# A pair of images with 61 instead of 62 gathers for its second image, the rows left over fetched singly by SyncE and ScalarE, and a new order of the loop

## What was changed

The second image of a pair is gathered by 61 indirect DMAs (the first still by 62). This leaves 256 rows of that image to be fetched one by one instead of 128: 176 by SyncE and 80 by ScalarE, in ten pieces of eight (`e_fetch0` to `e_fetch9`) placed in ScalarE's order. A third fetched tile, `second_rows`, holds one more row of every token. The wait for the moves out of a slot goes from TensorE (`e_up`) to Pool, and Pool also waits for the second image's indices at k = 4, for which `e_take` on VectorE waited before; a wait of `b_idx0` on TensorE is gone. SyncE writes the second list earlier, and stores the first image a round later. The orders of TensorE, ScalarE and VectorE in SCHEDULE are new; START, the order of the first round, is as it was.

```diff
-GC = (62, 62)
+GC = (62, 61)
-SINGLES = 128
+SINGLES = tuple(KPT * S - c * LANES for c in GC)
+ON_ACT, ACT_BATCH = 80, 8
+ON_SP = (SINGLES[0], SINGLES[1] - ON_ACT)
+ACT_FETCHES = ON_ACT // ACT_BATCH
...
     "act": """
-        b_hnT1 b_logits b_m0 a_ck b_m1 b_m2 b_m3 e_softmax1 b_m4 z_dots7b a_xnT b_m5 z_values7a b_m6 b_m7
-        z_values7b b_m8 a_hnT b_m9 z_back1 b_m10 b_m11 a_cT b_m12 b_m13 e_dots0b e_values0a e_values0b b_m14
-        b_m15 e_dots1b e_values1a a_v b_hnT2 a_expsa b_q a_expsb a_pTa a_pTb b_k e_dots2b e_values1b b_v b_expsa
-        b_expsb b_pTa b_pTb e_values2a e_dots3b b_oT e_values2b e_dots4b e_values3a b_hnT3 b_qha b_qhb
-        e_values3b e_dots5b e_values4a e_values4b e_values5a e_back0 a_oT e_values5b e_dots6b e_values6a
-        e_values6b b_softmax0
+        b_hnT1 b_logits b_m0 a_ck b_m1 z_dots7b z_values7a z_values7b a_xnT b_m2 b_m3 z_back1 e_fetch0 b_m4 b_m5
+        b_m6 b_m7 a_hnT b_m8 b_m9 e_fetch1 e_softmax1 b_m10 e_dots0b b_m11 b_m12 a_cT b_m13 e_fetch2 e_dots1b
+        b_m14 b_m15 e_values0a e_values0b e_values1a e_values1b a_v b_hnT2 a_expsa b_q a_expsb e_dots2b b_k
+        a_pTa a_pTb e_fetch3 b_v b_expsa b_expsb e_dots3b b_pTa b_pTb e_values2a e_values2b b_oT e_values3a
+        e_values3b b_hnT3 b_qha b_qhb e_dots4b e_dots5b e_values4a e_values4b a_oT e_back0 e_fetch4 e_fetch5
+        e_fetch6 e_values5a e_fetch7 e_fetch8 e_values5b e_dots6b e_values6a e_fetch9 e_values6b b_softmax0
     "dve": """
...
-        e_dots5a e_dots5b e_values5a b_keys0a b_keys0b e_sum0 b_best0a b_best0b b_keys1a b_idx0 e_dots6a
-        e_dots6b b_keys1b b_best1a e_values6a b_best1b b_sm1_0 a_out b_sm2_0 b_kept1
+        e_values4a e_values5a b_keys0a b_keys0b b_best0a b_best0b b_keys1a e_sum0 e_dots6a e_dots6b b_idx0
+        b_keys1b e_values6a b_best1a b_best1b b_sm1_0 a_out b_sm2_0 b_kept1
...
@@ pool @@
-                    if k == 0:
-                        pool.wait_ge(idx_ready[0].sem, idx_ready[0].at(pair, 1))
-                    else:
-                        pool.wait_ge(up_mm.sem, up_mm.at(pair, k - SLOTS + 1))
+                    if k % HQ == 0:
+                        pool.wait_ge(idx_ready[k // HQ].sem, idx_ready[k // HQ].at(pair, 1))
+                        pool.sem_inc(passed_pool, 1)
+                    pool.wait_ge(up_mm.sem, up_mm.at(pair, k - SLOTS + 1))
+                    pool.sem_inc(passed_pool, 1)
+                    pool.wait_ge(moved[k % SLOTS].sem, moved[k % SLOTS].at(pair, 2 * 16 * (k // SLOTS)))
...
@@ sync, serve() @@
                 fetches(pair, 0, (0, 1))
+                if not first:
+                    move(pair - 1, NQ - 1)
+                enlist(pair, 1)
...
+                if not first:
+                    store(pair - 1, 0)
                 fetches(pair, 0, (3,))
                 move(pair, 0)
                 fetches(pair, 0, (4, 5))
                 move(pair, 1)
-                enlist(pair, 1)
...
                 move(pair, 2)
-                fetches(pair, 1, (1, 2))
+                fetches(pair, 1, (1, 2, 3))
                 move(pair, 3)
-                fetches(pair, 1, (3, 4))
+                fetches(pair, 1, (4, 5, 6))
                 move(pair, HQ)
-                fetches(pair, 1, (5, 6))
+                fetches(pair, 1, (7, 8, 9))
                 move(pair, HQ + 1)
-                fetches(pair, 1, (7,))
+                fetches(pair, 1, (10,))
...
-                store(pair, 0)
                 move(pair, HQ + 2)
...
@@ scalar @@
+            def e_fetch(part):
+                def fetch(pair):
+                    if part == 0:
+                        act.wait_ge(listed[1].sem, listed[1].at(pair, listed[1].per))
+                        act.sem_inc(passed_act, 1)
+                        act.wait_ge(up_mm.sem, up_mm.at(pair - 1, 2 * HQ))
+                        act.sem_inc(passed_act, 1)
+                    at = ON_SP[1] + part * ACT_BATCH
+                    _, rows_of = nc.values_load_multi_w_load_instructions(
+                        singles[0:1, 1, at:at + ACT_BATCH], [mybir.EngineType.Activation], min_val=0,
...
+                    for i, row in enumerate(rows_of):
+                        act.dma_start(place_of(1, at + i).bitcast(U8), row_bytes[:, bass.ds(row, ROW_BYTES)]
+                                      ).then_inc(fetched_act.sem, 16)
...
@@ vector, e_dots @@
+                        if gathers_of(k) < QK - 2:
+                            dve.sem_inc(passed_dve, 1)
+                            dve.wait_ge(fetched_act.sem, fetched_act.at(pair, fetched_act.per))
```

More of the change, by code:

```diff
@@ L101 @@
     "pe": """
[L102 to L106, removed]
@@ L107 @@
-        e_up4a b_keys1a e_up4b a_oT b_spread0 a_out e_up5a e_up5b e_up6a b_spread1 e_up6b
+        a_x b_hnT1 a_cs b_logits b_mh0 a_ck b_mh1 a_enh b_mv1 b_mh2 b_mv2 b_mh3 a_xnT z_up7a z_up7b a_h0 b_mv3
+        b_mh4 b_mv4 b_mh5 z_back1 b_mv5 a_hnT b_mh6 b_mv6 b_mh7 b_mv7 b_mh8 b_mv8 b_mh9 a_down b_mv9 b_mh10
+        b_mv10 b_mh11 b_mv11 b_mh12 a_cT b_mv12 b_mh13 a_q b_mv13 b_mh14 b_mv14 b_mh15 a_k b_mv15 b_mv16 a_v
+        e_up0a e_up0b a_scoresa a_scoresb b_hnT2 e_up1a b_q a_pTa b_k a_pTb b_v e_up1b b_scoresa b_scoresb a_pva
@@ L108 @@
+        a_pvb b_pTa b_pTb b_pva b_pvb b_oT b_out e_up2a e_up2b b_hnT3 a_oT b_qha e_up3a b_qhb e_up3b b_keys0a
+        b_keys1a b_spread0 a_out e_back0 e_up4a e_up4b e_up5a e_up5b e_up6a b_spread1 e_up6b
     """.split(),
     "act": """
-        b_hnT1 b_logits b_m0 a_ck b_m1 b_m2 b_m3 e_softmax1 b_m4 z_dots7b a_xnT b_m5 z_values7a b_m6 b_m7
-        z_values7b b_m8 a_hnT b_m9 z_back1 b_m10 b_m11 a_cT b_m12 b_m13 e_dots0b e_values0a e_values0b b_m14
-        b_m15 e_dots1b e_values1a a_v b_hnT2 a_expsa b_q a_expsb a_pTa a_pTb b_k e_dots2b e_values1b b_v b_expsa
@@ L116 @@
+        a_pTa a_pTb e_fetch3 b_v b_expsa b_expsb e_dots3b b_pTa b_pTb e_values2a e_values2b b_oT e_values3a
+        e_values3b b_hnT3 b_qha b_qhb e_dots4b e_dots5b e_values4a e_values4b a_oT e_back0 e_fetch4 e_fetch5
+        e_fetch6 e_values5a e_fetch7 e_fetch8 e_values5b e_dots6b e_values6a e_fetch9 e_values6b b_softmax0
     """.split(),
     "dve": """
-        b_norm1 a_x a_cs b_router b_m1 a_enh z_dots7a b_m2 b_m3 e_sm1_1 z_dots7b b_m4 z_values7a b_m5 e_idx1
-        a_h0 b_m6 b_m7 b_m8 a_down b_m9 z_sum1 e_take b_m10 b_m11 e_dots0a e_dots0b b_m12 e_values0a a_q
@@ L120 @@
-        e_dots1a b_m13 e_dots1b a_k b_m14 e_values1a b_m15 b_m16 b_norm2 a_mx1 e_dots2a a_mx2 e_dots2b b_mx1
-        b_mx2 a_pvb e_sm2_1 e_dots3a e_values2a e_dots3b e_dots4a b_pvb e_dots4b e_values3a b_out e_values4a
-        e_dots5a e_dots5b e_values5a b_keys0a b_keys0b e_sum0 b_best0a b_best0b b_keys1a b_idx0 e_dots6a
-        e_dots6b b_keys1b b_best1a e_values6a b_best1b b_sm1_0 a_out b_sm2_0 b_kept1
+        b_norm1 a_x a_cs z_dots7a z_dots7b z_values7a a_enh b_router b_m1 b_m2 e_idx1 a_h0 b_m3 z_sum1 b_m4 b_m5
@@ new lines @@
+        e_take e_dots0a e_sm1_1 b_m6 b_m7 b_m8 e_dots0b b_m9 a_down b_m10 b_m11 b_m12 e_dots1a e_dots1b a_q
+        e_values0a e_values1a b_m13 b_m14 a_k b_m15 b_m16 b_norm2 a_mx1 a_mx2 e_dots2a e_dots2b e_values2a
+        e_dots3a b_mx1 b_mx2 e_dots3b a_pvb e_values3a b_pvb b_out e_dots4a e_sm2_1 e_dots4b e_dots5a e_dots5b
+        e_values4a e_values5a b_keys0a b_keys0b b_best0a b_best0b b_keys1a e_sum0 e_dots6a e_dots6b b_idx0
+        b_keys1b e_values6a b_best1a b_best1b b_sm1_0 a_out b_sm2_0 b_kept1
@@ L296, in fusion_program @@
         single_rows = sb("single_rows", [S, 2, 2 * D])
-        singles_idx = sb("singles_idx", [S, 2, 2], U32)
-        singles = sb("singles", [1, 2, SINGLES], U32)
+        singles_idx = sb("singles_idx", [S, 2, 3], U32)
+        second_rows = sb("second_rows", [S, 2 * D])
+        singles = sb("singles", [1, 2, max(SINGLES)], U32)
         last_list = sb("last_list", [1, 2, QK], U32)
@@ L324, in row_of, with place_of @@
                 return ring[0:S, k % SLOTS, r, :]
-            return moved_rows[:, j, :] if r == QK - 1 else single_rows[:, j, :]
+            return (second_rows, single_rows[:, j, :], moved_rows[:, j, :])[r - QK]
+        def place_of(j, i):
+            rest = S - 2 * GC[j]
+            if i < S:
+                return single_rows[i:i + 1, j, :]
+            i -= S
+            if i < rest:
+                return moved_rows[2 * GC[j] + i:2 * GC[j] + i + 1, j, :]
+            return second_rows[i - rest:i - rest + 1, :]
         HID_BANKS, QH_BANKS = (2, 5), (5, 2, 3, 5)
@@ L335, in fusion_program @@
         mask_sb = signal("mask_sb", 0)
-        passed_pool, passed_pe, passed_dve, passed_sp = (
-            ctx.enter_context(nc.semaphore("passed_" + e)) for e in ("pool", "pe", "dve", "sp"))
+        passed_pool, passed_pe, passed_dve, passed_sp, passed_act = (
+            ctx.enter_context(nc.semaphore("passed_" + e)) for e in ("pool", "pe", "dve", "sp", "act"))
         patches_in = signal("patches_in", 16)
@@ L403, in fusion_program @@
```

(75 more changed lines are left out.)

## The program it belongs to

```
indices = take_along_axis(all_idx, best_pos)      # tokens x 8 heads x 8
w_down, w_up = w_down_embed[indices], w_up_embed[indices]
x    = gelu(einsum('nd,nhkd->nhk', q_tok, w_down))
vals = x * softmax(best_s)
out  = einsum('nhk,nhkd->nd', vals, w_up)
h    = h + out
```

## The kernel as it stood

| | before |
|---|---|
| time, median of 3 (lowest, highest) | 2661.94 us (2661.82, 2663.32) |
| profiled execution: its time, its span | 2663.03 us, 2661.2 us |
| Pool busy | 1877.0 us, 71%, 1984 gathers |
| VectorE busy | 1861.2 us, 70% |
| TensorE busy, matmul | 1713.3 us, 64% |
| ScalarE busy | 1118.4 us, 42% |
| mean granted clock of TensorE | 0.77 |
| share of Pool's gathers (L449) and of "issue" in the chain that ended last | 45% and 22% |

### One profiled run, no edit

How to read it: one execution, slowest core, us unless ns; L and a number is a source line. 1 busy time by engine, 2 the same in 40 slices (tenths; PEclk the granted TensorE clock), 3 DMA queues, 4 the chain that set the end, 5 groups by cost and what they waited for, 6 DMA issues and landing times.

```text
span 2661.2 us, 54277 instructions
## 1 busy us (share of the span) xinstructions
PE 1713.3 (64%) x10784; PEld 1425.6 (54%) x10784; DVE 1861.2 (70%) x10734; ACT 1118.4 (42%) x3503; POOL 1877.0 (71%) x1988
## 2 busy tenths in 40 slices
PE   6948586684847768485766848576685847765312
PEld 4737565574646646464655737465464646654202
DVE  3567876768777676877777687776768777774722
ACT  1304435262543626254362625436262633634313
POOL 0037777777777777777777777777777777777776
PEclk8859687786968778696887878688786968776555
DMA  3014343434334343433434343343434333333333
GB/s 127 1 46 115 112 115 110 115 110 116 110 110 115 110 116 110 116 110 111 115 110 115 109 116 111 111 115 109 115 110 116 110 111 110 110 110 110 110 110 98
DMA packets 126578, 286.38 MB, mean 108 GB/s; under 512 B 45448, under 2 KB 60008, under 8 KB 126056
## 3 DMA queue, kind: packets, MB, share of 16 engines
q0 software_dynamic: 95232, 260.17, 34.2%
q1 hardware_dynamic: 30936, 23.46, 3.0%
q10 hardware_dynamic: 144, 0.39, 0.1%
HBM read 277.74 MB, written 2.06 MB: 105 GB/s over the span
## 4 chain that ended last, share of the span: by engine, by line
POOL 45%; issue 22%; DVE 20%; PE 9%; ACT 1%; DMA 1%; DVEq 1%; POOLq 0%; ACTq 0%; SPq 0%
POOL s_ring L449 45%; PE ps L610 8%; DVE s_ring L1477 3%; DVE s_i L1333 3%; DVE s_h L1292 2%; DVE s_s L1322 2%; DVE s_bpos L1355 1%; PE ps L899 1%; DMA s_ring<-rows,s_idx 1%; DVE s_best L1350 1%; DVE s_stats L1150 1%; ACT s_prob L1002 1%; PE ps L615 1%; DVE s_picked L1385 1%; DVE s_rs L1163 0%
## 5 line engine op out<-in xcount | busy, mean ns | idle before, releaser
L449 POOL DMA_INDIRECT s_ring<-rows,s_idx x1984 | 1876.8, 946 | 774.2 <-issue 598.7
L1083 ACT ACTIVATE s_ring<-s_ring,s_val 126x128 f32<-126x128 f32 x1970 | 597.8, 403 | 180.5 <-DVE s_val L1500 178.3
L1477 DVE CUSTOM_DVE_ANT_0 s_ring<-s_ring,ps 126x128 f32<-126x128 f32 x1970 | 426.7, 280 | 281.4 <-DMA s_ring<-rows,s_idx 224.6
L899 PE MATMUL ps<-s_w_tok,s_ring 126*128 126x126 f32 x1970 | 349.0, 340 | 340.3 <-ACT s_ring L1083 323.9
L899 PEld LDWEIGHTS ps<-s_w_tok,s_ring 126*128 126x128 f32 x1970 | 300.2, 181 | 368.2 <-ACT s_ring L1083 332.7
L610 PE MATMUL ps<-s_w_moe,s_hidT 128*126 128x128 f32 x2048 | 293.5, 290 | 71.5 <-DVEq L1298 54.5
L610 PEld LDWEIGHTS ps<-s_w_moe,s_hidT 128*126 128x126 f32 x2048 | 275.4, 202 | 110.1 <-ACT s_hidT L1037 64.8
L1292 DVE SCALAR_TENSOR_TENSOR s_h<-ps,s_wmoe,s_h 126x128 f32<-126x128 f32 x1024 | 287.5, 343 | 65.7 <-PE ps L610 39.0
L610 PE MATMUL ps<-s_hnTB,s_w_moe 128*128 128x252 f32 x1024 | 297.0, 418 | 0.0
L1037 ACT ACTIVATE s_hidT<-ps 128x504 f32<-128x504 f32 x256 | 148.0, 583 | 274.0 <-PE ps L610 274.0
L610 PEld LDWEIGHTS ps<-s_hnTB,s_w_moe 128*128 128x128 f32 x1024 | 192.7, 209 | 26.0 <-issue 10.3
(11 more groups left out here) (175 smaller groups left out, 2522.3 us busy)
## 6 DMA issues: line engine op xcount, KB each, us to landing
s_single_rows<-rows SPq DMA_DIRECT2D x4032, 1.0 KB
s_ring<-rows,s_idx POOLq DMA_INDIRECT x1984, 2.7
s_patches<-patches SPq DMA_DIRECT2D x16, 294.0 KB
s_w_moe<-pack_moe SPq DMA_DIRECT2D x1, 4128.0 KB, 16.2
s_moved_rows<-s_ring SPq DMA_DIRECT2D x192, 16.0 KB
out<-s_y SPq DMA_DIRECT2D x32, 63.0 KB
s_moved_rows<-rows SPq DMA_DIRECT2D x92, 1.0 KB
s_h<-txt SPq DMA_DIRECT2D x16, 77.0 KB
```

What stands on the lines that cost most here:

```text
L449: pool.indirect_dma_start(ring[:, k % SLOTS, r, :], None, rows, bass.IndirectOffsetOnAxis(ap=idx[:, k // HQ, col:col + 1], axis=0),).then_ ...
L899: last = pe.matmul(ps[0:D, 7, j * S:(j + 1) * S], row_of(k, r)[:, D:2 * D], ident[0:S, 0:S], start=k % HQ == 0 and r == 0, stop=k % HQ == ...
L1083: last = act.activation(row, row, ACT.Copy, scale=val[:, k % 2, r:r + 1])
L1477: dve.tensor_tensor_reduce(out=row, in0=row, in1=qcur[:, k // HQ, :], scale=1.0, scalar=0.0, op0=ALU.mult, op1=ALU.add, accum_out=xd[:, b, ...
```

## Timing with the edit

The edit saved 0.64% of the run time.

| | before | after |
|---|---|---|
| time, median of 6 (lowest, highest) | 2662.85 us (2661.82, 2667.22) | 2644.79 us (2644.01, 2649.58) |
| ratio after / before | | 0.9936, 95% interval 0.9926 to 0.9947 |
| span of the profiled execution | 2661.2 us | 2642.2 us |
| Pool: gathers, busy | 1984, 1877.0 us | 1968, 1861.2 us |
| ScalarE busy | 1118.4 us | 1125.2 us |

The kernel is faster by 0.64%, or 18.1 us by the medians.

The account below looks back on a forecast made before the run. Pool was taken to bound the kernel, with one gather every 1.25 us: 2661.9 us less 20.0 us for 16 gathers plus 1 us of added waits gives 2643 us, range 2639 to 2654 us.

Parts of the forecast that it names:

- 20.0 us: On Pool: one gather fewer in each of 16 pairs, at 1.251 us each, all of it on the path while Pool stays fed.
- Pool's added waits: On Pool: some nine more waits a pair, put at 1 us in all.
- The head and the end: Before Pool's first gather (START is the same) and the 10.7 us behind its last: both should stay as they were.
- SyncE has room for 48 more fetches a pair: On SyncE: 48 more fetches at 0.36 us are 17 us a pair, against about 22 us of waiting for gathers; fits narrowly.
- ScalarE has room for its 80 fetches: On ScalarE: 29 us of fetches a pair beside 70 us of work in 155 us; each piece holds its queue about 3 us.
- strongest way to a slower kernel: ScalarE's fetches and new order delay TensorE's slot or VectorE's indices; Pool stands 1.8 us or more a pair, about 2672 us.
- The indices' margin: First indices' copy, 12 us ahead of Pool's need, now stands behind the dots of quarter 6, costing some 4 us of that.

## Review

### Why the prediction was right

The forecast was 2643 us (2639 to 2654), faster with a chance of 0.87; measured were 2644.79 us, and 0.9936 of the time before. The mechanism was right; one term of the sum was too small, and its cause was another than the one given.

- **The main cause: Pool issues one gather every 1.25 us from its first to its last, and the change takes 16 of them away.** Forecast were 20.0 us. Pool's run from first to last gather became 18.0 us shorter (2480.4 to 2462.4 us). With 62 gathers put back, and the new order, the moved waits and ScalarE's fetches kept, the kernel took 2664.0 us, 0.999 of the kernel before (0.9980 to 0.9999), so the count is what pays. The other way round, 61 gathers and the moved waits with the old order and without ScalarE's fetches took 2645.9 us (0.9908 to 0.9941 of the kernel before), so the new order is not what pays.
- **Pool's added waits were put at 1 us; what was lost was 2 us, and for another reason.** Gaps of 0.05 us or more over the usual step sum to 3.0 us against 0.8 us before. Of these 2.6 us are two gaps in the first pair, at the starts of its quarters 4 and 6, each 0.9 to 1.0 us behind the matmuls that free the slot; no later round has one over 0.2 us. With the new order and no fetches on ScalarE the two are there (0.4 and 1.8 us), with the old order, the same added waits and no fetches they are not. So it is the new order that cost them, in the first round alone, and the added waits cost next to nothing.
- **The head and the end were to stay.** The first gather came 0.7 us earlier, and the part behind the last one's start went from 10.7 to 10.4 us: in effect right.
- **SyncE has room for 48 more fetches a pair: right, and it was close.** 17 us of issuing were forecast, 18 us measured; its waits for gathers fell by 19 us a round, from 351.7 to 66.8 us in all, and 5.9 us of waits of every kind were left in a round. When it was given ScalarE's 80 as well, the kernel took 3072.8 us in its one run: SyncE then waited 1.4 us in a round of 180.5 us. The Trainium skill, page "DMA: Bandwidth & Descriptors", section "Issuing engines are not separate DMA queues", says that starting DMAs from several engines saves only the time of the sequencer, "which is usually small relative to the DMA itself". The run agrees with the first half: the issuing time is what the second engine saved. How small it is beside one DMA of 1 KB no run here shows, but it added up: at 0.38 us each, 80 of them a round made the kernel 428 us longer.
- **ScalarE has room for its 80 fetches: right for the changed kernel, but room was not what decided it.** It compared 29 us of issuing and 70 us of work with 155 us. Left out, the 80 fetches changed nothing (2645.9 us, 0.9921 of the kernel before, 0.9904 to 0.9937). But room in the sum is not enough. With the old order and three pieces of eight ahead of the scaling of quarter 0, the kernel took 2679.0 us (1.0042 of before): TensorE freed the ring's first slot 79.7 us into the round, where Pool wanted it at 77.6 us. With all ten pieces late in the old order it took 2812.4 us: a sum for which VectorE waits ahead of the next indices came late, VectorE stood still for 10.4 us, Pool waited 4.2 us for the indices, and the delay reached the first slot too (some 9.5 us more). With the old order and no fetches it took 2645.9 us. So the new order brings no time itself; it is what lets ScalarE carry the fetches, though only two placements in the old order were tried. The prediction named both ways, a slot or the indices too late, as its strongest way to a slower kernel (2672 us), and the two runs show that they were real. In the changed kernel the slot came free 3.7 us ahead of Pool, against 5.5 us before.
- **The indices' margin, 12 us less 4 us, held.** They were there 13 us ahead of Pool's next pair before and 7 us ahead after, so it shrank by some 6 us, not 4.

### What to carry to other kernels

When one engine issues without a gap from its first instruction to its last, the worth of a change is the number of issues it drops times the step between them, and here that came within 2 us of 20. What must be checked for each engine that takes over the work is not the share of its idle time but each deadline in its queue: how far ahead of the bound's need the slot or the list came free, and what stands in front of it. The same 80 fetches cost nothing in the order that was made for them, 33 us in the old order with three pieces early, and 167 us with all of them late.

### What the runs showed of the hardware

A single fetch of 1 KB whose row number comes from a register took SyncE 0.36 to 0.38 us of queue time (11.42 us for 32, 24.55 us for 64) and ScalarE about 0.34 us (2.70 us for 8); in the changed kernel, where the two issue in the same round, SyncE's was 0.38 us (18.12 us for 48). Pool's step stayed at 1.25 us a gather with ScalarE issuing 80 DMAs a round beside it and without them: no slowing of its gathers was seen. ScalarE's pieces show no busy time in the engine's sum, yet ScalarE's next instruction waits behind them; in the changed kernel this stands as 224.8 us of "issue" ahead of its scaling of rows (L1103), where the kernel before has 2.0 us.
